# V projected 512 columns at a time from one weight buffer

### What is the reference?

```
def attn(x):                          # x: 16 x 2048 x 1024, 16 heads of 64
    keys    = x @ triu(Wk).T
    queries = x @ tril(Wq).T
    values  = x @ Wv.T
    att = softmax(queries @ keys^T / 8)          # per head
    return (att @ values) @ Wu.T + bu

x = x + layernorm(attn(layernorm(x)))
pooled = layernorm(x) summed over 16 blocks of 64 columns
x = x + layernorm(layernorm(x) @ weight.T + pooled @ disha)
```

### What was edited?

V is projected in two halves of 512 columns; a group is one row block, 8 matmuls of 512 columns, and there are 16 groups per half. There is one weight buffer, as large as the two before, loaded by two DMAs for each half; a half's load waits for the last matmul of the half before. In batch 0 the head runs 14 of the 16 groups of the first half and unit 0 the other two; units 1 to 3 of window 0 run the second half. For batch 1 all 16 groups of the first half run in the last window of batch 0, from its step 65 on, mixed with K, Y, X and F groups; before, the 8 groups of the first quarter ran at the end of steps 94 to 126.

```diff
+NVH = 14
...
-            self.head[c] += [("V", 0, 0, 2 * c), ("V", 0, 0, 2 * c + 1)]
+            self.head[c] += [("V", 0, 0, 4 * c + i) for i in range(4) if 4 * c + i < NVH]
...
             for fc in range(NFC):
                 g = [("Q", b, 1, 0)] if b and fc == 0 else []
+                if wi == 0 and fc == 0:
+                    g += [("V", 0, 0, tc) for tc in range(NVH, NTC)]
...
-                p = fc // 2 + 1
-                if p < 4:
-                    g += [("V", b, p, 4 * (fc % 2) + i) for i in range(4)]
+                if 1 <= fc < 4:
+                    g += [("V", b, 1, tc) for tc in range(NTC) if tc * 3 // NTC == fc - 1]
...
-                lead = 5 if wi == 0 and fc == 0 else 0
+                lead = 2 if wi == 0 and fc == 0 else 0
...
-            self.lay([*y[0], *y[1], *x[0], gap, *f[0], *y[2], *x[1], gap, *f[1], *y[3], *x[2], gap,
-                      *f[2]], s0 + 15, s0 + 94)
-            self.lay([*x[3]] + [("K", b + 1, 0, i) for i in range(4)] + [*f[3], ("Q", b + 1, 0, 0)]
-                     + [("V", b + 1, 0, i) for i in range(8)], s0 + 94, s0 + 126)
+            self.lay([*y[0], *y[1], gap, *x[0], gap, *f[0], *y[2], *x[1]], s0 + 14, s0 + 62)
+            v = [("V", b + 1, 0, tc) for tc in range(NTC)]
+            k = [("K", b + 1, 0, q) for q in range(4)]
+            self.lay([*v[0:3], *f[1], *v[3:5], *y[3], *v[5:7], *x[2], *k[0:2], *f[2], *x[3], *v[7:12],
+                      *k[2:4], *f[3], *v[12:16], ("Q", b + 1, 0, 0)], s0 + 65, s0 + 126)
...
-    wvb = [sb(f"wvb{j}", [128, NDC * 256], BF16) for j in range(2)]
+    wvb = sb("wvb", [128, NDC * 512], BF16)
...
                 for i in range(lo, hi):
-                    k, dc = divmod(i, NDC)
-                    t0 = dc * T + (2 * tp + k) * 128
-                    m = e.matmul(ps[:, k * 256:(k + 1) * 256], lnxt[:, t0:t0 + 128],
-                                 wvb[p % 2][:, dc * 256:(dc + 1) * 256],
-                                 start=(i == 0), stop=(dc == NDC - 1), skip_group_check=True)
+                    m = e.matmul(ps[:, :], lnxt[:, i * T + tc * 128:i * T + (tc + 1) * 128],
+                                 wvb[:, i * 512:(i + 1) * 512], start=(i == 0), stop=(i == NDC - 1))
...
-                    e.wait_ge(av_mm, ((b * NW - 1) * NFC + 2 * p + 2) * NST)
+                    e.wait_ge(av_mm, ((b * NW - 1) * NFC + 4 * p + 4) * NST)
...
-            n = b * 4 + p
-            if n >= 2:
-                e.wait_ge(f_mm, tt.at[("V", (n - 2) // 4, (n - 2) % 4, 7)] + 1)
-            e.dma_start(wvb[n % 2][:], w_d["wv"][p * 128:(p + 1) * 128, :]
-                        ).then_inc(ld_wv[n % 2], 16)
+            n = b * 2 + p
+            if n:
+                e.wait_ge(f_mm, tt.at[("V", (n - 1) // 2, (n - 1) % 2, NTC - 1)] + 1)
+            for k in range(2):
+                e.dma_start(wvb[:, k * 2048:(k + 1) * 2048],
+                            w_d["wv"][p * 128:(p + 1) * 128, k * 2048:(k + 1) * 2048]
+                            ).then_inc(ld_wv, 16)
...
-            if tc in (3, 11):
-                load_wv(0, tc // 8)
+            if tc == 3:
+                load_wv(0, 0)
```

More of the change, by code:

```diff
@@ L105, in parts @@
             return 4
-        return 16 if g[0] == "V" else 8
+        return 8
     @staticmethod
     def weight(g):
-        return {"V": 0.5, "X": 0.28, "L": 0.28, "A": 0.28}.get(g[0], 1.0)
+        return {"X": 0.28, "L": 0.28, "A": 0.28}.get(g[0], 1.0)
     def lay(self, groups, s0, s1):
@@ L236, in after @@
                 self.dve[s].append(("ev", g))
-                if g[3] == 7 and (g[2] + 2 < 4 or g[1] + 1 < NB):
-                    nb, np_ = (g[1], g[2] + 2) if g[2] + 2 < 4 else (g[1] + 1, g[2] - 2)
-                    self.pool[s].append(("wv", nb, np_))
+                if g[3] == NTC - 1 and (g[2] == 0 or g[1] + 1 < NB):
+                    self.pool[s].append(("wv", g[1] + g[2], 1 - g[2]))
             elif g[0] == "K":
@@ L284, in services @@
         room = 0.0
-        self.pool[0] = [("wk", 0, 2), ("wq", 2), ("wv", 0, 2)]
+        self.pool[0] = [("wk", 0, 2), ("wq", 2)]
         for s in range(NG):
@@ L336, in build_nc @@
            for k in ("wk", "wq", "wu", "wf")}
-    w_d["wv"] = nc.dram_tensor("wv", [512, 2048], F32, kind="ExternalInput").ap()
+    w_d["wv"] = nc.dram_tensor("wv", [256, 4096], F32, kind="ExternalInput").ap()
     bu_d = nc.dram_tensor("bu", [1, D], F32, kind="ExternalInput").ap()
@@ L403, in build_nc @@
     ld_wq = [sem(f"ld_wq{j}") for j in range(2)]
-    ld_wv = [sem(f"ld_wv{j}") for j in range(2)]
+    ld_wv = sem("ld_wv")
     ld_wu, ld_wf = sem("ld_wu"), sem("ld_wf")
@@ L538, in av_step @@
             if u == 0 and sub == 0:
-                e.wait_ge(f_ev, tt.at[("V", 0, 0, j)] + 1)
-            elif sub == 0 and j == 0 and w == 0 and fc % 2 == 0:
-                e.wait_ge(f_ev, tt.at[("V", b, fc // 2, 7)] + 1)
+                e.wait_ge(f_ev, tt.at[("V", 0, 0, 2 * j + 1)] + 1)
+            elif sub == 0 and j == 0 and w == 0 and fc % 4 == 0:
+                e.wait_ge(f_ev, tt.at[("V", b, fc // 4, NTC - 1)] + 1)
             e.wait_ge(p_exp, s + 1)
@@ L592, in group @@
             elif g[0] == "V":
-                _, b, p, tp = g
+                _, b, p, tc = g
                 if lo == 0:
-                    e.wait_ge(ld_wv[p % 2], 16 * (b * 2 + p // 2 + 1))
+                    e.wait_ge(ld_wv, 32 * (b * 2 + p + 1))
                     if p == 0:
-                        ln_wait(b, tp // 2)
+                        ln_wait(b, tc // 4)
                 for i in range(lo, hi):
-                    k, dc = divmod(i, NDC)
-                    t0 = dc * T + (2 * tp + k) * 128
-                    m = e.matmul(ps[:, k * 256:(k + 1) * 256], lnxt[:, t0:t0 + 128],
-                                 wvb[p % 2][:, dc * 256:(dc + 1) * 256],
-                                 start=(i == 0), stop=(dc == NDC - 1), skip_group_check=True)
+                    m = e.matmul(ps[:, :], lnxt[:, i * T + tc * 128:i * T + (tc + 1) * 128],
+                                 wvb[:, i * 512:(i + 1) * 512], start=(i == 0), stop=(i == NDC - 1))
             elif g[0] == "A":
@@ L625, in group @@
                 if n >= NIT - 2:
-                    src, q0 = wvb[0], (n % 2) * D
+                    src, q0 = wvb, (n % 2) * D
                     if lo == 0:
@@ L790, in evict @@
             elif g[0] == "V":
-                _, b, p, tp = g
+                _, b, p, tc = g
                 if b:
-                    e.wait_ge(av_mm, ((b * NW - 1) * NFC + 2 * p + 2) * NST)
+                    e.wait_ge(av_mm, ((b * NW - 1) * NFC + 4 * p + 4) * NST)
                 op = e.tensor_copy(
                     vp[:].rearrange("p (tc g c) -> p tc g c", tc=NTC, g=16)
-                    [:, 2 * tp:2 * tp + 2, 4 * p:4 * p + 4, 0:64],
-                    ps[:, :].rearrange("p (tc g c) -> p tc g c", tc=2, g=4))
+                    [:, tc, 8 * p:8 * p + 8, 0:64],
+                    ps[:, :].rearrange("p (g c) -> p g c", g=8))
             elif g[0] == "A":
@@ L803, in evict @@
                     fc = u % NFC
-                    op = e.tensor_copy(wvb[0][:].rearrange("p (t c) -> p t c", t=2)
+                    op = e.tensor_copy(wvb[:, 0:2 * D].rearrange("p (t c) -> p t c", t=2)
                                        [:, :, fc * 128:(fc + 1) * 128],
@@ L1106 @@
     wq = np.ascontiguousarray(wq.transpose(0, 3, 2, 1)).reshape(D, D)
-    wv = np.asarray(L0_attn_Wv, dtype=np.float32).reshape(4, 256, 8, 128)
-    wv = np.ascontiguousarray(wv.transpose(0, 3, 2, 1)).reshape(512, 2048)
+    wv = np.asarray(L0_attn_Wv, dtype=np.float32).reshape(2, 512, 8, 128)
+    wv = np.ascontiguousarray(wv.transpose(0, 3, 2, 1)).reshape(256, 4096)
     wu = np.ascontiguousarray(np.asarray(L0_attn_Wu, dtype=np.float32).T)
```

### What does the profiler show before the change?

How to read it: one execution, slowest core, us unless ns; L and a number is a source line. 1 busy time by engine, 2 the same in 40 slices (tenths; PEclk the granted TensorE clock), 3 DMA queues, 4 the chain that set the end, 5 groups by cost and what they waited for, 6 DMA issues and landing times.

```text
span 1380.3 us, 42458 instructions; the slowest of 8 cores (1373.5 to 1380.3 us)
## 1 busy us (share of the span) xinstructions
PE 1233.7 (89%) x15680; PEld 663.2 (48%) x15680; DVE 762.0 (55%) x1547; ACT 1038.3 (75%) x1075; POOL 122.5 (9%) x237
## 2 busy tenths in 40 slices
PE   3899998999989999999999888889998999999974
PEld 2556664444444444444665555444444444444431
DVE  5533434577657765765355555346553665376655
ACT  5666669888888989986645555788988988988740
POOL 2211100010101000000000000000000100000000
PEclk9999999999999999999999998899999999999986
DMA  7635413332242315431312101131213121311110
GB/s 206 128 59 87 76 24 80 87 99 79 81 119 75 107 52 161 98 82 42 81 23 37 44 18 37 38 74 45 64 30 79 27 59 36 92 53 52 56 68 31
DMA packets 86644, 96.13 MB, mean 70 GB/s; under 512 B 53424, under 2 KB 67760, under 8 KB 86448
## 3 DMA queue, kind: packets, MB, share of 16 engines
q1 hardware_dynamic: 73776, 75.58, 18.1%
q0 software_dynamic: 12672, 17.83, 9.3%
HBM read 82.38 MB, written 28.84 MB: 81 GB/s over the span
## 4 chain that ended last, share of the span: by engine, by line
PE 65%; DVE 11%; ACT 9%; issue 8%; DMA 5%; POOL 1%; DVEq 1%; ACTq 0%; POOLq 0%; SPq 0%
PE psO L549 17%; PE psS L520 16%; ACT pt L739 8%; PE psF L633 8%; PE psF L601 8%; PE psF L642 7%; PE psF L589 4%; PE psF L578 4%; DMA yt<-x 1%; DMA o_b<-obt 1%; DVE lnx L817 1%; DMA aot<-o_b 1%; DMA out<-xt 1%; DVE ft L835 1%; DVE yt L829 1%
## 5 line engine op out<-in xcount | busy, mean ns | idle before, releaser
L739 ACT ACTIVATE pt<-psS 128x1024 bf16<-128x1024 f32 x1024 | 1000.3, 1032 | 274.5 <-PE psS L523 244.3
L520 PE MATMUL psS<-qf,kfm 64*128 64x256 bf16 x2048 | 384.3, 275 | 36.6 <-ACT pt L739 32.9
L549 PE MATMUL psO<-vp,pt 128*128 128x65 bf16 x8192 | 415.3, 196 | 1.2 <-DVE vp L794 0.6
L549 PEld LDWEIGHTS psO<-vp,pt 128*128 128x128 bf16 x8192 | 306.4, 98 | 192.6 <-issue 192.4
L523 PE MATMUL psS<-qf,kfm 64*128 64x256 bf16 x2048 | 386.9, 276 | 0.0
L520 PEld LDWEIGHTS psS<-qf,kfm 64*128 64x128 bf16 x2048 | 124.1, 94 | 308.5 <-issue 288.9
L633 PE MATMUL psF<-wut,aot 128*128 128x512 bf16 x480 | 140.5, 386 | 17.8 <-DMA aot<-o_b 11.5
L642 PE MATMUL psF<-wft,lnx 128*128 128x512 bf16 x480 | 138.7, 382 | 3.5 <-DVE lnx L817 3.3
L601 PE MATMUL psF<-wvb,lnxt 128*128 128x256 bf16 x1024 | 122.1, 273 | 0.0
L523 PEld LDWEIGHTS psS<-qf,kfm 64*128 64x128 bf16 x2048 | 120.6, 94 | 0.0
L601 PEld LDWEIGHTS psF<-wvb,lnxt 128*128 128x128 bf16 x1024 | 96.5, 98 | 13.0 <-issue 0.2
(11 more groups left out here) (83 smaller groups left out, 884.4 us busy)
## 6 DMA issues: line engine op xcount, KB each, us to landing
xt<-x SPq DMA_DIRECT2D x60, 512.0 KB, 4.0
out<-xt SPq DMA_DIRECT2D x32, 512.0 KB, 2.7
aot<-o_b SPq DMA_DIRECT2D x30, 256.0 KB, 3.4
o_b<-obt SPq DMA_DIRECT2D x56, 128.0 KB, 2.5
wvb<-wv POOLq DMA_DIRECT2D x8, 512.0 KB, 5.8
ln_b<-lnt SPq DMA_DIRECT2D x16, 256.0 KB, 2.1
lnxt<-ln_b SPq DMA_DIRECT2D x16, 256.0 KB, 4.8
yt<-x SPq DMA_DIRECT2D x4, 512.0 KB, 8.7
```

What stands on the lines that cost most here:

```text
L520: e.matmul(ps[:, i * 256:(i + 1) * 256], kfm[0:64, k0:k0 + 128], qf[0:64, q0:q0 + 256], start=(i == 0), stop=True, tile_position=(0, 0), s ...
L549: m = e.matmul(ps[:, c0:c0 + 65], p[:, h * 512 + i * 256 + qb * 128: h * 512 + i * 256 + (qb + 1) * 128], vp[:, v0:v0 + 65], start=(kc == ...
L739: e.activation(pt[s % 4][:, :], psS[s % 2][:, :], AF.Exp, scale=SCALE).then_inc(p_exp, 1)
```

### What were the times without the change?

| what | value |
|---|---|
| median of 3 runs | 1387.07 us (1386.05 to 1479.85) |
| profiled execution: time, span | 1381.87 us, 1380.3 us |
| TensorE matmuls busy | 1233.7 us (89%), 15680 matmuls |
| ScalarE busy | 1038.3 us (75%) |
| VectorE busy | 762.0 us (55%) |
| V matmuls (L601) | 1024 of 256 columns, mean 273 ns, busy 122.1 us |
| their weight loads | 1024, mean 98 ns |
| V evictions (L794) | 64, mean 694 ns |
| V weight loads (L1047) | 8 of 512 KB as stored on chip, 5.8 us from issue to landing (median) |

### What was predicted before the run?

The prediction took TensorE to bound the kernel where the change acts. Its terms, +3 (units 4 and 5), +1 (larger first load) and -2 us (batch 1's move), gave about +2 on 1387: 1389 us, range 1377 to 1400.

### What happened to the run time?

Run time stayed within half a per cent, up by 0.23%.

The changed kernel takes 1391.09 us against 1386.85 us (medians of 20 runs each), a ratio of 1.0023 with a 95% interval of 1.0013 to 1.0034: 3 us slower, clear of the noise. The medians count every run, the ratio leaves out those in which one die ran several per cent slow at a lower granted clock. Timed again later beside other kernels it took 1389.03 against 1387.55 us, 1.0015 (1.0004 to 1.0027).

A forecast was written before the change was run, and what follows sets the result against it.

The forecast's parts named there:

- Units 4 and 5 of window 0 falling to ScalarE's pace: Batch 0, window 0: left with short K and Q groups, ScalarE limits, TensorE idles some 1.5 us in each; about 3 us lost.
- The head longer by 10.5 us, and window 0 shorter by what it lost: Batch 0: the head gets 14 V groups for 8 and ends about 10.5 us later; the first window loses the same 10.5.
- One microsecond for a first load twice as large: Head of batch 0: the first V group waits for a weight load twice as large, costing about 1 us.
- A gain of 2 us where V groups of batch 1 move into the last window of batch 0: Batch boundary: 14 us of V leaves batch 1's first window; most is paid again in that last window, about 2 us stay.
- The wider matmul removes no TensorE time: V's projection: 512 columns save nothing; sixteen matmuls of 256 take 1.91 us, eight of 512 1.89; saved weight loads were hidden.
- The rival: Both batches: the second half's load lands late, TensorE stands still some 15 us each, 1417 us; slower by over 2% given 0.04.

### Why was the prediction right?

The forecast was 1389 us, 2 us slower and no change by 2%; measured were 1391 us, 3.2 us slower by the ratio of 1.0023 (1.0013 to 1.0034). The main cause is the move of V groups in batch 0: made alone, in the old 256 columns and with two buffers, it takes 1390.85 against 1386.59 us, 1.0040 (1.0026 to 1.0055). The mechanism of that move was forecast rightly; that the total came so close is in part luck, since two smaller misses partly cancel.

- Units 4 and 5 of window 0 falling to ScalarE's pace, "about 3 us lost": right. They shorten from 44.5 to 34.8 us (medians of eight cores), and TensorE's idle time in them grows from 1.0 to 3.5 us. With the second half of V spread over units 1 to 5 instead of 1 to 3, and all else of that move kept, the time went back from 1390.85 to 1386.84 us: 4.0 us hung on how these units are filled, 2.9 of which the profiles show in window 0.
- The head longer by 10.5 us, and window 0 shorter by what it lost: right in its parts, with the loss above between them. The head grew by 12.2 us in the changed kernel's profile and by 9.9 to 12.5 in those of the kernels with the same head work; window 0 fell by 6.9. Up to 2 us of the 12.2 may be the granted clock: in the head it was at its lower level for 8.5 us, in the profile before for 3.8 (means of the cores).
- One microsecond for a first load twice as large: not shown in the time. Two kernels in 256 columns with all moves, one with the two loads apart and one with both together and early, took 1.0054 and 1.0053 of the kernel before. The first V matmul does start about 2 us later in the four profiles with the larger early load (34.6 to 35.2 us against 32.8 to 33.0), but their heads are no longer than others.
- A gain of 2 us where V groups of batch 1 move into the last window of batch 0: not there, and this step of the sum failed. Adding that move to the one in batch 0 went from 1.0040 to 1.0054, with intervals that overlap; in the traces the last window of batch 0 paid 10.4 us and the next window gave back 11.3. The prediction put TensorE's clock at nothing. In the next window of every kernel with this move TensorE waits 4.3 us or more in one piece and its granted clock falls from 2.4 to 1.2 GHz; the time at the lower clock there grew from 13.7 to 21.8 us, an estimated 4 us lost. By that estimate the work moved was worth a gain and the clock took it; no run here holds the clock still to show it.
- "The wider matmul removes no TensorE time": this step failed too. With all else of the changed kernel kept, 256 columns take 1393.11 us and 512 take 1389.03; the width gives back some 3 to 4 us of what the moves cost. The prediction had the sign in its own row, 1.91 us for sixteen matmuls of 256 columns and 1.89 for eight of 512, and rounded it away; 0.02 us for each of 64 groups is 1.3 us. For the rest, the profiles show the 256 columns longer at the lower clock; that the width is the reason isn't shown. The weight loads were indeed hidden: V's were busy for 50 us less, and the time changed by 3 to 4.
- The rival, TensorE standing still for the second half's weights behind the one buffer: it didn't come. In batch 0 the load goes out at about 86 us and has landed at 97 (medians of the cores), and its first matmul starts at 111; in batch 1 it goes out at 690, has landed at 699 and is used from 726. The waits of TensorE in window 0 of batch 0 have no entry for it.

So the two misses have opposite signs: in 256 columns all the moves cost 6 to 7.5 us (1.0044 to 1.0054 of the kernel before), where the prediction had 2, and the width gave back 3 to 4, where it had none.

The Trainium skill bears on the width: "TensorE: Matmul & The Clock Gate", section "Back-to-back issue gap", gives an isolated matmul's step as its columns at 2.4 per ns and 2.5 ns more. This case's trace agrees: 109 ns for 256 columns and 216 for 512, where the rule says 109.2 and 215.8. The section holds that the rule over-counts in a stream of weight loads and matmuls, with about 131 ns for 512 columns there; this trace, which is such a stream, does not bear that out. By the rule two narrow matmuls for a wide one cost 2.5 ns, an estimate of 1.3 us for 512 pairs, the same as from the rows; the 3 to 4 us measured are more than it explains.

### What carries over to other kernels?

Where work that fills the gaps is moved between stages, price the stage that loses it by its next limit: TensorE's time leaves it only down to the pace of the next engine, here ScalarE's exponentials. Look also at the waits that the new order gathers: here one of 4.3 us came with a fall of the clock, and by estimate the gain of the second move went with it. A larger unit of work can force the bad place: with halves of 512 columns the second half must be ready before unit 4, so nothing of V is left for units 4 and 5, while quarters could be spread to unit 5. And a change of two parts that nearly cancel is only understood when each is run alone, in enough rounds to tell 0.3%.

### What did the runs show of the hardware that was not expected?

- With two matmuls of 256 columns for each of 512 in V alone, the changed kernel took 1393.11 us in place of 1389.03, though V's weight loads were hidden behind matmuls; V's own steps explain 1.3 us of it (0.02 us for each of 64 groups).
- In all 40 core profiles with the move between the batches (four kernels, one of them twice) TensorE waited 4.3 to 4.7 us in the third unit of window 0 of batch 1, and its granted clock then fell from 2.4 to 1.2 GHz; in the 24 without that move its longest wait in that window was 1.6 us and the clock didn't fall in that unit. Over the runs that the ratios use the mean granted clock was 0.969 to 0.970 with the move and 0.974 to 0.975 without.
- The head of one and the same program varied by 2.7 us between two profiled executions (first attention matmul at 79.0 and 76.3 us, medians of eight cores), with the lower clock in it for 6.8 and 3.4 us, so a difference of 2 us in a head can't be read from one profile of each kernel.
